# Cross attention with an image branch: the softmax factor moved into the exponent, and the split of the rest shared by ScalarE and GpSimd

## The chip, the cores and the metric

The kernel runs on one core of a Trainium2 chip. The metric is the device time of one execution in microseconds; lower is better. Engines are called TensorE (PE in the profile), VectorE (DVE), ScalarE (ACT), GpSimd (POOL) and SyncE (SP).

## The reference

B = 2, S = 2048, C = 640, 20 heads of 32, 154 context rows of which the last 4 are image rows.

```python
q = heads(hidden_states @ W_q)
k_t, v_t = heads(text_ehs @ W_k), heads(text_ehs @ W_v)
probs_t = softmax(einsum('bhsd,bhtd->bhst', q, k_t) * attn_scale)
text_out = einsum('bhst,bhtd->bhsd', probs_t, v_t)
k_ip, v_ip = heads(ip_ehs @ W_k_ip), heads(ip_ehs @ W_v_ip)
attn_scores = einsum('bhsd,bhnd->bhsn', q, k_ip) * attn_scale
qsem = l2norm(einsum('bhst,bte->bhse', probs_t, text_ehs))
sem = einsum('bhse,bne->bhsn', qsem, l2norm(ip_ehs))
probs_ip = softmax(attn_scores + 0.5 * sem) * spatial_mask
ip_out = einsum('bhsn,bhnd->bhsd', probs_ip, v_ip)
out = (text_out + ip_out) @ W_out + b_out + residual
```

## The kernel before

The 4096 rows are 32 tiles of 128. The heads are worked on in groups of four, so a tile has five steps, g = 0 to 4, and there are 160 groups. The first and the last pair of tiles of each batch are written out; the pairs between run in a hardware loop. Each engine has its own program with its own fixed order, and the engines meet only at semaphores. What one engine does late delays everything queued behind it on that engine.

The products are done in two f16 halves: a matrix is split into a high part (rounded to f16) and a low part (what is left), and three products of the four are summed. The high part is made by ScalarE and the low part by VectorE. To keep the low part in the range of f16, the values are multiplied by a power of two, for the exponentials `P_UP` = 2^14.

The 150 text columns of a head are 128 and a rest (22, taken as 32 columns). The 128 are transposed in f32 by TensorE and split from PSUM: `e_high` (ScalarE, a copy times 2^14) and `e_low` (VectorE, the same product less the high part). The rest is split before the transpose, in SBUF, by GpSimd in `split_rest`: L507 multiplies the f32 values by 2^14 into `rest_up`, L508 does it again with an f16 result (the high part), L511 subtracts the two. TensorE then transposes both f16 parts together (`transpose_rest`, L1275), and ScalarE copies them out of PSUM (`copy_rest`).

In step g, with group i, the orders are:
- TensorE: scores of group i + 1 (L1209), transposes of the exponentials of i (L1268), in step 0 also the last fifth of the next tile's queries, the main product of i - 1 (L1252, L1259), the transposes of the rest of i (L1275); then, by step, the transposes of the output rows (step 0, L1221, L1222), the output product (steps 1 to 3, L1233, L1235), the transposes of x (step 3) and the queries (step 4, L1197).
- ScalarE: in step 0 a copy of the queries, in step 4 one of x; `e_high` of i; `exps` of i + 1 (a copy of the image scores, then four exponentials, L718; TensorE's next step waits for the last one); `copy_rest` of i; `copy_stats` of i - 1, which waits for VectorE's `group_dots`; in step 0 `out_high`, in step 1 the squares of x (L616), in step 4 the four-way exponential `exp_ip` (L726).
- VectorE: `maxima` of i + 1 (L934, then the bias of the exponentials, L769); low parts of x, queries and output rows by step (`out_low`, L1013, in step 1); `e_low`; `group_dots` of i - 1 (L952); in step 1 `tail_a`; in step 4 `tail_b` (L981, L986, L990, L992) and `tail_c` (L998 to L1006), which belong to the image softmax of the tile before.
- GpSimd: `split_rest` of i; in step 1 the bias onto the residual (L496), in step 2 the scaling of x and of the text output (L450, L490), in steps 3 and 4 the inverse norms (L482).
- SyncE issues all the transfers.

Many of the copies and low parts go through two helpers, so that they carry the helper's line: ScalarE's `copy` is L609, VectorE's `low_part` L773.

Of the kernel before, what the change touches and what calls it, by code (L numbers as in the profile page):

```python
# [20 lines left out]

# [1 line left out]

# [8 lines left out]
ALU = mybir.AluOpType  # L32
AX_X = mybir.AxisListType.X

P = 128
# [9 lines left out]
def repeated(ap, axis, n):  # L45

    shape = list(ap.shape)
    shape[axis] = n
    return ap.broadcast_to(shape)


def xattn_program(nc, x, ctx, mask, w_q, w_k, w_v, w_k_ip, w_v_ip, w_out, b_out, out):
# [31 lines left out]
    with ExitStack() as stack:  # L84
        def sb(name, shape, dt=F32):
            return stack.enter_context(nc.sbuf_tensor(name, shape, dt))

        def sem(name):
            return stack.enter_context(nc.semaphore(name))
# [6 lines left out]
        ident16 = sb("ident16", [P, P], F16)  # L96
        minus_half = sb("minus_half", [P, HEADS])
        tiny = sb("tiny", [P, 1])
        p_up = sb("p_up", [P, 1])
        wq_hl = sb("wq_hl", [P, 2, CC, C], F16)  # L100
        wo_hl = sb("wo_hl", [P, 2, CC, C], F16)
        wv_hl = sb("wv_hl", [P, 2, B, C], F16)
# [63 lines left out]
        assert cut[0] <= cut_inputs  # L166
        e = part(P, NG, HG, T)
        e_rest = part(P, 2, 2, 2, 32, dt=F16)
        rest_up = part(P, 2, 2, 32)
        eT = part(P, 2, 2, HG * P, dt=F16)  # L170
        rT = part(P, 2, 2, P, dt=F16)
        stats = part(P, 2, HEADS, W_G)
# [31 lines left out]
        def F(k):  # L204
            return fac[:, k:k + 1]

        def N(k):
# [21 lines left out]
        xT_psum, xT_hi, xT_lo = (sem(n) for n in ("xT_psum", "xT_hi", "xT_lo"))  # L229

        q_psum, q_hi, q_lo = ([sem(n + "_0123"), sem(n + "_4")] for n in ("q_psum", "q_hi", "q_lo"))
        scores, max_ready, bias_ready, e_ready, rest_scaled, rest_hi, rest_lo = (
            sem(n) for n in ("scores", "max_ready", "bias_ready", "e_ready", "rest_scaled", "rest_hi",
                             "rest_lo"))
        eT_psum, rT_psum, eT_hi, eT_lo, rT_ready, prod, stats_ready, dots = (
            sem(n) for n in ("eT_psum", "rT_psum", "eT_hi", "eT_lo", "rT_ready", "prod", "stats_ready", "dots"))
        z_link, z_ready, text_ready, nsq_ready, ninv_ready, chain = (
# [77 lines left out]
        def known(n):  # L315
            return isinstance(n, int)
# [97 lines left out]
        def _(pool):  # L414
# [4 lines left out]
                                    ).then_inc(ident_ready, 1)  # L419
            nc.gpsimd.memset(minus_half[:], -0.5).then_inc(half_ready, 1)  # L420
            nc.gpsimd.memset(tiny[:], 1e-36).then_inc(half_ready, 1)
            nc.gpsimd.memset(p_up[:], 2.0 ** 14).then_inc(half_ready, 1)
            nc.gpsimd.memset(ip_pick[:], 0.0).then_inc(pick_ready, 1)
            for q in range(4):
                pool.wait_ge(pick_ready, 1 + q)
# [7 lines left out]
            pool.wait_ge(half_ready, 3)  # L433
            nc.gpsimd.tensor_tensor(ip_rn, ip_sqg, minus_half[0:B * NIP, 0:1], ALU.pow
                                    ).then_inc(ip_rn_ready, 1)

# [59 lines left out]
                nc.gpsimd.tensor_tensor(x_res[:, u, :], x_res[:, u, :], bias_sb[:], ALU.add  # L496
                                        ).then_inc(res_ready, 1)

            def split_rest(i, g):

                src = e[:, g, :, 0:32].rearrange("p (a h) t -> p a h t", a=2)
                up = repeated(repeated(repeated(p_up[:].rearrange("p (a h t) -> p a h t", a=1, h=1), 3, 32), 2, 2),
                              1, 2)
                pool.wait_ge(e_ready, i + 1)
                if not (known(i) and i < 1):
                    pool.wait_ge(rT_psum, i)
                nc.gpsimd.tensor_tensor(rest_up, src, up, ALU.mult).then_inc(rest_scaled, 1)  # L507
                nc.gpsimd.tensor_tensor(e_rest[:, :, HI], src, up, ALU.mult).then_inc(rest_hi, 1)  # L508
                pool.wait_ge(rest_scaled, i + 1)
                pool.wait_ge(rest_hi, i + 1)  # L510
                nc.gpsimd.tensor_tensor(e_rest[:, :, LO], rest_up, e_rest[:, :, HI], ALU.subtract  # L511
                                        ).then_inc(rest_lo, 1)

            for n, u, _b, _f in tiles(pool):
                for g in range(NG):
                    split_rest(n * NG + g, g)
                    if g == 1 and not before(n, 2):
                        residual(n - 2, u)
                    if g == 2 and loads_ahead(n):
                        unit_rows(n + 2, u)  # L520
                    if g == 2 and not before(n, 1):
                        text_part(n - 1, 1 - u)

                    last_tile = known(n) and n + 1 >= NT
                    if g == 2 and last_tile:
                        norm_inverse(n - 1, 0)
                        norm_inverse(n - 1, 1)
                    if g in (3, 4) and not before(n, 1) and not last_tile:
                        norm_inverse(n - 1, g - 3)
# [77 lines left out]
        def _(act):  # L607
            def copy(o, i, scale=1.0):
                return nc.scalar.activation(o, i, ACT.Copy, scale=scale)  # L609
# [77 lines left out]
            def e_high(i, par):  # L687

                act.wait_ge(eT_psum, i + 1)
                if not (known(i) and i < 2):  # L690
                    act.wait_ge(prod, i - 1)
                copy(eT[:, par, HI, :], ps[:, BANK_T, :], P_UP).then_inc(eT_hi, 1)

            def copy_rest(i, par):

                act.wait_ge(rT_psum, i + 1)
                copy(rT[:, par].rearrange("p a s -> p (a s)"),
                     ps[:, BANK_T + 1, 0:P].bitcast(F16)).then_inc(rT_ready, 1)

            def copy_stats(i, g, u):  # L700

# [31 lines left out]
                     ).then_inc(oT_hi, 1)  # L733

            exps(0, 0, 0, 0)
            for n, u, _b, _f in tiles(act):
                for g in range(NG):
                    i = n * NG + g
                    par = (u * NG + g) % 2
                    if g == 0 and not before(n, 1) and not (known(n) and n + 1 >= NT):  # L740
                        q_high(n + 1, 1 - u, 0)
                    if g == 4 and loads_ahead(n):
                        x_high(n + 2)
                    e_high(i, par)
                    if not (known(i) and i == NT * NG - 1):
                        beside = g == 0 and not before(n, 1) and not (known(n) and n + 1 >= NT)
                        exps(i + 1, 1 - par, (g + 1) % NG, u if g < NG - 1 else 1 - u,
                             (n + 1, 1 - u) if beside else None)
                    copy_rest(i, par)
                    if not (known(i) and i < 1):  # L750
                        copy_stats(i - 1, (g - 1) % NG, u if g >= 1 else 1 - u)
                    if g == 0 and not before(n, 2):
                        out_high(n - 2)
                    if g == 1 and loads_ahead(n):
                        row_squares(n + 2, u)
                    if g == (3 if known(n) and n + 1 >= NT else 4) and not before(n, 1):
                        exp_ip(n - 1)
# [7 lines left out]
        def _(dve):  # L765
# [46 lines left out]
            def factors(kind):  # L812
                if kind == "kT":
                    magnitude(N_CTX, 0, None, R_CTX)
                    link(ts(F(AF), F(R_CTX), 2.0 ** 9))
                    link(ts(F(GF), F(R_CTX), F(R_CTX)))
                    link(ts(F(GSC), F(GF), EPS * EPS * 2.0 ** -10))
                    link(ts(F(GSC), F(GSC), 1e-37, op0=ALU.max))
# [111 lines left out]
            def maxima(i, par, g, u):  # L930

                dve.wait_ge(scores, i + 1)
                src = ps[:, BANK_B:BANK_B + 2, 0:2 * TA].rearrange("p b (h t) -> p b h t", h=2)
                nc.vector.tensor_reduce(s_max[:, par, 0:HG].rearrange("p (b h) -> p b h", b=2),  # L934
                                        src[:, :, :, 0:T], axis=AX_X, op=ALU.max).then_inc(max_ready, 1)
                dve.wait_ge(max_ready, i + 1)


                ts(s_bias[:, par, :, 0:2], s_max[:, par, :].rearrange("p (b h) -> p b h", h=2),
                   row_c[:, u:u + 1], -1.0).then_inc(bias_ready, 1)  # L940

            def e_low(i, par):
                dve.wait_ge(eT_hi, i + 1)
                low_part(eT[:, par, LO, :], ps[:, BANK_T, :], P_UP, eT[:, par, HI, :]).then_inc(eT_lo, 1)

            def group_dots(i, g, u):

# [30 lines left out]
            def tail_b(n, u):  # L978

                dve.wait_ge(ninv_ready, 2 * n + 2)  # L980
                nc.vector.tensor_tensor(sem_raw, stats[:, u, :, W_A:W_Z],  # L981
                                        repeated(n_inv.rearrange("p (h a) -> p h a", a=1), 2, NIP), ALU.mult
                                        ).then_inc(chain, 1)
                dve.wait_ge(chain, n * CH + 2)
                dve.wait_ge(ip_kept_ready, n + 1)
                nc.vector.scalar_tensor_tensor(out=fused, in0=sem_raw, scalar=SEM_SCALE * 2.0 ** -14,  # L986
                                               in1=ip_kept, op0=ALU.mult, op1=ALU.add
                                               ).then_inc(chain, 1)
                dve.wait_ge(chain, n * CH + 3)
# [386 lines left out]
```

## Time and profile before

| | |
|---|---|
| runs | 829.43, 830.52, 831.67 us, median 830.52 |
| profiled execution | 833.82 us, its span 832.0 us |
| mean granted clock of TensorE | 0.977 |
| TensorE busy, share of the span | 92% |
| VectorE | 84% |
| ScalarE | 70% |
| GpSimd | 57% |
| instructions | 25662 |

The span runs from the first to the last instruction. Busy shares are means over a preparation of some 108 us, the main loop, and an end of some 30 us. An instruction's time begins before the one ahead of it on its engine has ended, as the engines are pipelined; so differences of starts say more than sums of durations.

### The profile page before, as it was taken

How to read it: one execution, taken by the hardware profiler on the slowest of the kernel's cores; microseconds unless marked ns; L12 is line 12 of the kernel's file. 1: busy time of each engine (PE TensorE's matmuls, PEld its weight loads, DVE VectorE, ACT ScalarE, POOL GpSimd, SP SyncE). 2: the span in 40 equal slices, each digit the busy share in tenths (PEclk: the TensorE clock that was granted, in tenths of full speed). 3: DMA queues.
4: the chain of work that ended last, by engine and by line, in shares of the span. 5: the costliest groups of instructions: out<-in, count | busy, mean ns of one | idle time of the engine just before them, and what ended most of it. 6: DMA issues, size and time to landing. Idle time of an engine off the chain costs nothing.

```text
span 832.0 us, 25662 instructions
## 1 busy us (share of the span) xinstructions
PE 766.7 (92%) x8509; PEld 658.1 (79%) x8509; DVE 695.3 (84%) x2584; ACT 580.3 (70%) x1593; POOL 475.1 (57%) x734
## 2 busy tenths in 40 slices
PE   4998648899999999999999999999999999999884
PEld 3666437788888888888888888888888888888772
DVE  5558858898999888989898999889888888889863
ACT  1126658777777777777777888777777787777730
POOL 1300024666666666666667666666666666666551
PEclk9999969999999999999999999999999999999997
DMA  8573121222222222222222222222222222222110
GB/s 317 205 200 132 29 80 24 64 78 79 77 75 76 76 76 76 77 79 79 79 81 81 81 81 81 71 64 72 63 79 77 76 76 76 76 76 59 53 33 32
DMA packets 49892, 70.10 MB, mean 84 GB/s; under 512 B 15320, under 2 KB 31720, under 8 KB 49840
## 3 DMA queue, kind: packets, MB, share of 16 engines
q1 hardware_dynamic: 49840, 69.45, 28.0%
q8 instruction: 28, 0.46, 0.2%
q14 instruction: 24, 0.20, 0.1%
HBM read 36.41 MB, written 10.49 MB: 56 GB/s over the span
## 4 chain that ended last, share of the span: by engine, by line
PE 74%; DVE 14%; SPq 4%; issue 4%; DMA 1%; ACT 1%; POOL 1%; POOLq 0%; DVEq 0%; ACTq 0%
PE ps L1197 15%; PE ps L1233 15%; PE ps L1252 14%; PE ps L1268 6%; PE ps L1209 5%; DVE area L934 4%; SPq L384 3%; DVE area L1013 3%; PE ps L1259 3%; PE ps L1235 3%; PE ps L1168 3%; PE ps L1221 2%; PE ps L1177 2%; PE ps L1185 2%; PE ps L1275 1%
## 5 line engine op out<-in xcount | busy, mean ns | idle before, releaser
L609 ACT ACTIVATE area<-ps 128x512 f16<-128x512 f32 (+7 forms) x624 | 275.8, 465 | 143.9 <-PE ps L1268 53.4
L718 ACT ACTIVATE area<-ps,area,row_c 128x150 f32<-128x150 f32 x640 | 257.6, 495 | 1.4
L1252 PE MATMUL ps<-t_main,area 128*128 128x187 f16 x1920 | 203.2, 246 | 2.6 <-ACT area L609 1.9
L507 POOL TENSOR_TENSOR area<-area,p_up 128x128 f32<-128x128 f32 x160 | 64.2, 401 | 206.8 <-ACT area L718 193.9
L934 DVE TENSOR_REDUCE area<-ps 128x4 f32<-128x600 f32 x160 | 125.1, 782 | 55.0 <-PE ps L1209 46.9
L1252 PEld LDWEIGHTS ps<-t_main,area 128*128 128x128 f16 x1920 | 157.2, 98 | 16.6 <-issue 10.5
L952 DVE CUSTOM_DVE_ANT_0 area<-ps,area 128x150 f32<-128x150 f32 x640 | 161.2, 308 | 9.4 <-PE ps L1259 9.2
L1233 PE MATMUL ps<-wo_hl,area 128*128 128x320 f16 x960 | 161.9, 303 | 6.5 <-DVE area L1013 5.8
L773 DVE SCALAR_TENSOR_TENSOR area<-ps,area 128x512 f16<-128x512 f32 (+2 forms) x256 | 158.8, 650 | 3.3 <-ACT area L609 1.5
L1197 PE MATMUL ps<-area,wq_hl 128*128 128x128 f16 x2400 | 145.7, 220 | 3.6 <-DVE area L773 3.6
L1197 PEld LDWEIGHTS ps<-area,wq_hl 128*128 128x128 f16 x2400 | 138.0, 98 | 7.8 <-issue 3.6
L482 POOL TENSOR_TENSOR area<-area,minus_half 128x10 f32<-128x10 f32 x64 | 125.2, 1957 | 7.6 <-DVE area L973 7.6
L1233 PEld LDWEIGHTS ps<-wo_hl,area 128*128 128x128 f16 x960 | 91.1, 99 | 43.1 <-DVE area L1013 11.8
L1268 PE MATMUL ps<-ident,area 128*128 128x128 f32 x640 | 97.3, 275 | 0.2 <-issue 0.2
L1209 PE MATMUL ps<-k_tab,area 128*128 128x154 f16 x640 | 69.5, 231 | 24.8 <-ACT area L718 9.6
L1259 PE MATMUL ps<-t_rest,area 128*128 128x118 f16 x640 | 86.5, 217 | 0.0
L511 POOL TENSOR_TENSOR area<-area 128x128 f16<-128x128 f32 x160 | 68.9, 431 | 22.9
L1209 PEld LDWEIGHTS ps<-k_tab,area 128*128 128x128 f16 x640 | 49.0, 98 | 38.2 <-issue 33.3
L1268 PEld LDWEIGHTS ps<-ident,area 128*128 128x128 f32 x640 | 68.9, 142 | 0.4 <-issue 0.4
L508 POOL TENSOR_TENSOR area<-area,p_up 128x128 f16<-128x128 f32 x160 | 65.4, 409 | 0.0
L1259 PEld LDWEIGHTS ps<-t_rest,area 128*128 128x128 f16 x640 | 58.1, 98 | 0.1
L1235 PE MATMUL ps<-wv_hl,area 128*128 128x320 f16 x192 | 57.9, 302 | 0.0
(111 smaller groups left out, 940.3 us busy)
## 6 DMA issues: line engine op xcount, KB each, us to landing
area<-area SPq DMA_DIRECT2D x512, 40.0 KB, 1.9
x_in<-in_x SPq DMA_DIRECT2D x32, 320.0 KB, 3.1
area<-in_x SPq DMA_DIRECT2D x32, 320.0 KB, 3.3
out<-area SPq DMA_DIRECT2D x32, 320.0 KB, 2.3
area<-in_L_xattn_W_k SPq DMA_DIRECT2D x2, 1280.0 KB, 10.4
area<-in_L_xattn_W_v SPq DMA_DIRECT2D x1, 2560.0 KB, 17.9
area<-in_L_xattn_W_k_ip SPq DMA_DIRECT2D x1, 2560.0 KB, 9.7
area<-in_L_xattn_W_v_ip SPq DMA_DIRECT2D x1, 2560.0 KB, 9.2
```

The costliest lines, as they stand in the source:

```text
L482: nc.gpsimd.tensor_tensor(n_inv[:, heads], n_sq[:, heads], minus_half[:, heads], ALU.pow).then_inc(ninv_ready, 1)
L609: return nc.scalar.activation(o, i, ACT.Copy, scale=scale)
L718: last = nc.scalar.activation(e[:, g, j, :], src, ACT.Exp, bias=s_bias[:, par, j // 2, j % 2:j % 2 + 1], scale=row_c[:, u:u + 1])
L773: return nc.vector.scalar_tensor_tensor(out=o, in0=i, scalar=f, in1=high, op0=ALU.mult, op1=ALU.subtract)
L934: nc.vector.tensor_reduce(s_max[:, par, 0:HG].rearrange("p (b h) -> p b h", b=2), src[:, :, :, 0:T], axis=AX_X, op=ALU.max).then_inc(max_r ...
L952: last = nc.vector.tensor_tensor_reduce(out=e[:, g, j, :], in0=ps[:, BANK_N + j // 2, lo:lo + T], in1=e[:, g, j, :], scale=1.0, scalar=0.0 ...
L1197: last = nc.tensor.matmul(ps_m[:, k * P:(k + 1) * P], wq_hl[:, w_part, c, k * P:(k + 1) * P], xT[:, x_part, c, :], start=(first and k in ( ...
L1209: last = nc.tensor.matmul(ps[:, BANK_B + j // 2, (j % 2) * TA:(j % 2 + 1) * TA], q_stack[:, u, j, g * P:(g + 1) * P], k_tab[:, j, b, g, :] ...
L1233: nc.tensor.matmul(dst, oT[:, o_part, c, :], wo_hl[:, w_part, c, cols], start=((o_part, w_part) == PASSES[0] and c == 0), stop=False)
L1252: nc.tensor.matmul(ps[:, BANK_N + pr, hh * W:(hh + 1) * W], eT[:, par, e_part, j * P:(j + 1) * P], t_main[:, t_part, b, g * HG + j, :], st ...
L1259: last = nc.tensor.matmul(dst, rT[:, par, pr, :], t_rest[:, t_part, b, 2 * g + pr], start=False, stop=(t_part == 1), skip_group_check=True)
L1268: last = nc.tensor.transpose(ps[:, BANK_T, j * P:(j + 1) * P], e[:, g, j, TR:T], ident[:])
```

## The change

The factor 2^14 of the exponentials is no longer a multiplication. The bias of the exponential gets log(2^14) added, so `e` itself is larger by 2^14. `maxima` writes the negated maximum, so that the second step of L769 is free for the addition. `e_high` copies without a factor, `e_low` is a plain subtraction. The high part of the rest is a copy on ScalarE, `rest_high`, of the next group, between `copy_rest` and `copy_stats`; GpSimd makes the low part with one subtraction, `rest_low`. The tiles `rest_up` and `p_up` go. Two constants follow from the larger `e`.

```diff
-            def split_rest(i, g):
-
-                src = e[:, g, :, 0:32].rearrange("p (a h) t -> p a h t", a=2)
-                up = repeated(repeated(repeated(p_up[:].rearrange("p (a h t) -> p a h t", a=1, h=1), 3, 32), 2, 2),
-                              1, 2)
-                pool.wait_ge(e_ready, i + 1)
-                if not (known(i) and i < 1):
-                    pool.wait_ge(rT_psum, i)
-                nc.gpsimd.tensor_tensor(rest_up, src, up, ALU.mult).then_inc(rest_scaled, 1)
-                nc.gpsimd.tensor_tensor(e_rest[:, :, HI], src, up, ALU.mult).then_inc(rest_hi, 1)
-                pool.wait_ge(rest_scaled, i + 1)
+            def rest_low(i, g):
+
                 pool.wait_ge(rest_hi, i + 1)
-                nc.gpsimd.tensor_tensor(e_rest[:, :, LO], rest_up, e_rest[:, :, HI], ALU.subtract
-                                        ).then_inc(rest_lo, 1)
+                nc.gpsimd.tensor_tensor(e_rest[:, :, LO], e[:, g, :, 0:32].rearrange("p (a h) t -> p a h t", a=2),
+                                        e_rest[:, :, HI], ALU.subtract).then_inc(rest_lo, 1)
...
-                copy(eT[:, par, HI, :], ps[:, BANK_T, :], P_UP).then_inc(eT_hi, 1)
+                copy(eT[:, par, HI, :], ps[:, BANK_T, :]).then_inc(eT_hi, 1)
...
+            def rest_high(i, g):
+
+                act.wait_ge(e_ready, i + 1)
+                if not (known(i) and i < 1):
+                    act.wait_ge(rT_psum, i)
+                copy(e_rest[:, :, HI], e[:, g, :, 0:32].rearrange("p (a h) t -> p a h t", a=2)).then_inc(rest_hi, 1)
...
             exps(0, 0, 0, 0)
+            rest_high(0, 0)
...
                     copy_rest(i, par)
+                    if not (known(i) and i == NT * NG - 1):
+                        rest_high(i + 1, (g + 1) % NG)
                     if not (known(i) and i < 1):
                         copy_stats(i - 1, (g - 1) % NG, u if g >= 1 else 1 - u)
...
-                                        src[:, :, :, 0:T], axis=AX_X, op=ALU.max).then_inc(max_ready, 1)
+                                        src[:, :, :, 0:T], axis=AX_X, op=ALU.max, negate=True
+                                        ).then_inc(max_ready, 1)
...
-                   row_c[:, u:u + 1], -1.0).then_inc(bias_ready, 1)
+                   row_c[:, u:u + 1], math.log(P_UP), op1=ALU.add).then_inc(bias_ready, 1)
...
-                low_part(eT[:, par, LO, :], ps[:, BANK_T, :], P_UP, eT[:, par, HI, :]).then_inc(eT_lo, 1)
+                nc.vector.tensor_tensor(eT[:, par, LO, :], ps[:, BANK_T, :], eT[:, par, HI, :], ALU.subtract
+                                        ).then_inc(eT_lo, 1)
...
-                nc.vector.scalar_tensor_tensor(out=fused, in0=sem_raw, scalar=SEM_SCALE * 2.0 ** -14,
+                nc.vector.scalar_tensor_tensor(out=fused, in0=sem_raw, scalar=SEM_SCALE * 2.0 ** -7,
```

## Rows read from the trace of the kernel before

**Rows 1.** Busy time by stretch: us of each engine, granted clock, DMA.
```profile
core 0: us, PE busy (x) PEld busy (x) DVE busy (x) ACT busy (x) POOL busy (x), PEclk, DMA share, GB/s
158.00:780.00 622.00, 611.50 (x7201) 539.10 (x7200) 557.80 (x2215) 489.62 (x1352) 417.46 (x633) 1.00 0.27 76
```

**Rows 2.** TensorE in order of time, steps 0 and 1 of one tile: start, duration.
```profile
608.85 0.43 PE L1209 MATMUL ps<-k_tab,area 128*128 128x154 f16 x4
...
612.68 0.43 PE L1209 MATMUL ps<-k_tab,area 128*128 128x154 f16 x4
```

**Rows 3.** VectorE in order of time, step 4 and step 0 of that tile.
```profile
606.88 0.36 DVE L981 TENSOR_TENSOR area<-area 128x80 f32<-128x80 f32 x1
607.27 0.32 DVE L986 SCALAR_TENSOR_TENSOR area<-area 128x80 f32<-128x80 f32 x1
...
607.90 0.27 DVE L992 TENSOR_TENSOR area<-area 128x80 f32<-128x80 f32 x1
...
609.65 0.77 DVE L934 TENSOR_REDUCE area<-ps 128x4 f32<-128x600 f32 x1
```

**Rows 4.** ScalarE in order of time, the same stretch; in brackets idle before.
```profile
606.50 0.79 ACT L609 ACTIVATE area<-ps 128x256 f16<-128x256 f16 x2
...
609.83 0.60 ACT L609 ACTIVATE area<-ps 128x512 f16<-128x512 f32 x1 [0.18 <-PE ps L1268]
610.46 0.27 ACT L609 ACTIVATE area<-ps,row_ip 128x16 f32<-128x16 f32 x1
...
611.33 1.21 ACT L718 ACTIVATE area<-ps,area,row_c 128x150 f32<-128x150 f32 x3
612.41 0.40 ACT L609 ACTIVATE area<-ps 128x256 f16<-128x256 f16 x1
613.04 1.49 ACT L609 ACTIVATE area<-ps 128x148 f32<-128x148 f32 x3 [0.22 <-DVE area L952]
```

**Rows 5.** GpSimd in order of time, the same stretch.
```profile
606.74 0.40 POOL L507 TENSOR_TENSOR area<-area,p_up 128x128 f32<-128x128 f32 x1 [0.61 <-ACT area L718]
...
607.64 0.43 POOL L511 TENSOR_TENSOR area<-area 128x128 f16<-128x128 f32 x1
...
612.62 0.40 POOL L507 TENSOR_TENSOR area<-area,p_up 128x128 f32<-128x128 f32 x1 [4.55 <-ACT area L718]
```

**Rows 6.** VectorE in order of time, step 4 and step 0 of another tile.
```profile
456.25 0.24 DVE L986 SCALAR_TENSOR_TENSOR area<-area 128x80 f32<-128x80 f32 x1
...
458.40 0.78 DVE L934 TENSOR_REDUCE area<-ps 128x4 f32<-128x600 f32 x1
```

**Rows 7.** GpSimd in order of time, step 4 of that other tile.
```profile
456.26 0.52 POOL L511 TENSOR_TENSOR area<-area 128x128 f16<-128x128 f32 x1
```

**Rows 8.** TensorE in order of time, steps 0 and 1 of that other tile.
```profile
457.80 0.43 PE L1209 MATMUL ps<-k_tab,area 128*128 128x154 f16 x4
...
461.36 0.43 PE L1209 MATMUL ps<-k_tab,area 128*128 128x154 f16 x4
```

**Rows 9.** Single lines of VectorE: duration in ns, least, median, most.
```profile
L981 DVE TENSOR_TENSOR area<-area x32: 241/357/1300, 152.6 to 812.6; 128x80 f32<-128x80 f32 x32
...
L992 DVE TENSOR_TENSOR area<-area x32: 241/266/1191, 153.5 to 815.7; 128x80 f32<-128x80 f32 x32
```

**Rows 10.** Groups by line and shape: busy us, mean ns, idle before.
```profile
L616 ACT ACTIVATE area<-x_in 128x640 f32<-128x640 f32 x32 | 23.3, 728 | 0.0
...
L726 ACT ACTIVATE area<-area 128x80 f32<-128x80 f32 x32 | 8.6, 269 | 37.1 <-DVE area L992 37.1
...
L773 DVE SCALAR_TENSOR_TENSOR area<-ps,area 128x512 f16<-128x512 f32 x192 | 128.9, 684 | 3.3 <-ACT area L609 1.5
...
L1013 DVE TENSOR_TENSOR area<-ps,area 128x768 f16<-128x768 f32 x32 | 30.4, 950 | 3.6 <-ACT area L609 3.6
```

**Rows 11.** Who waited for whom: us in total, times, longest.
```profile
ACT area L609 <- DVE area L952: 43.1, 126, 2.6
```

**Rows 12.** GpSimd in order of time at the start of the main loop.
```profile
114.78 0.39 POOL L507 TENSOR_TENSOR area<-area,p_up 128x128 f32<-128x128 f32 x1 [6.82 <-issue]
```

**Rows 13.** TensorE in order of time, the same stretch.
```profile
116.16 0.39 PE L1275 MATMUL ps<-ident,area 128*128 128x128 f16 x2 [3.29 <-POOL area L511]
```

More of the change, by code:

```diff
@@ L24 @@
+import math
 from contextlib import ExitStack
@@ L98, in xattn_program @@
         tiny = sb("tiny", [P, 1])
-        p_up = sb("p_up", [P, 1])
         wq_hl = sb("wq_hl", [P, 2, CC, C], F16)
@@ L168, in xattn_program @@
         e_rest = part(P, 2, 2, 2, 32, dt=F16)
-        rest_up = part(P, 2, 2, 32)
         eT = part(P, 2, 2, HG * P, dt=F16)
@@ L231, in xattn_program @@
         q_psum, q_hi, q_lo = ([sem(n + "_0123"), sem(n + "_4")] for n in ("q_psum", "q_hi", "q_lo"))
-        scores, max_ready, bias_ready, e_ready, rest_scaled, rest_hi, rest_lo = (
-            sem(n) for n in ("scores", "max_ready", "bias_ready", "e_ready", "rest_scaled", "rest_hi",
-                             "rest_lo"))
+        scores, max_ready, bias_ready, e_ready, rest_hi, rest_lo = (
+            sem(n) for n in ("scores", "max_ready", "bias_ready", "e_ready", "rest_hi", "rest_lo"))
         eT_psum, rT_psum, eT_hi, eT_lo, rT_ready, prod, stats_ready, dots = (
@@ L421, in _ @@
             nc.gpsimd.memset(tiny[:], 1e-36).then_inc(half_ready, 1)
-            nc.gpsimd.memset(p_up[:], 2.0 ** 14).then_inc(half_ready, 1)
             nc.gpsimd.memset(ip_pick[:], 0.0).then_inc(pick_ready, 1)
@@ L432, in _ @@
             pool.wait_ge(ip_guard, 1)
-            pool.wait_ge(half_ready, 3)
+            pool.wait_ge(half_ready, 2)
             nc.gpsimd.tensor_tensor(ip_rn, ip_sqg, minus_half[0:B * NIP, 0:1], ALU.pow
@@ L497, in residual @@
                                         ).then_inc(res_ready, 1)
-            def split_rest(i, g):
-                src = e[:, g, :, 0:32].rearrange("p (a h) t -> p a h t", a=2)
-                up = repeated(repeated(repeated(p_up[:].rearrange("p (a h t) -> p a h t", a=1, h=1), 3, 32), 2, 2),
-                              1, 2)
-                pool.wait_ge(e_ready, i + 1)
-                if not (known(i) and i < 1):
-                    pool.wait_ge(rT_psum, i)
-                nc.gpsimd.tensor_tensor(rest_up, src, up, ALU.mult).then_inc(rest_scaled, 1)
-                nc.gpsimd.tensor_tensor(e_rest[:, :, HI], src, up, ALU.mult).then_inc(rest_hi, 1)
-                pool.wait_ge(rest_scaled, i + 1)
+            def rest_low(i, g):
                 pool.wait_ge(rest_hi, i + 1)
-                nc.gpsimd.tensor_tensor(e_rest[:, :, LO], rest_up, e_rest[:, :, HI], ALU.subtract
-                                        ).then_inc(rest_lo, 1)
+                nc.gpsimd.tensor_tensor(e_rest[:, :, LO], e[:, g, :, 0:32].rearrange("p (a h) t -> p a h t", a=2),
+                                        e_rest[:, :, HI], ALU.subtract).then_inc(rest_lo, 1)
             for n, u, _b, _f in tiles(pool):
                 for g in range(NG):
-                    split_rest(n * NG + g, g)
+                    rest_low(n * NG + g, g)
                     if g == 1 and not before(n, 2):
@@ L816, in factors @@
                     link(ts(F(GF), F(R_CTX), F(R_CTX)))
-                    link(ts(F(GSC), F(GF), EPS * EPS * 2.0 ** -10))
-                    link(ts(F(GSC), F(GSC), 1e-37, op0=ALU.max))
+                    link(ts(F(GSC), F(GF), EPS * EPS * 2.0 ** -10 * P_UP))
+                    link(ts(F(GSC), F(GSC), 1e-37 * P_UP, op0=ALU.max))
                     link(ts(F(G2F), F(GF), 2.0 ** 5))
```

## The prediction

> **What bounds the kernel now.** I read the busy time by stretch first. From 158 to 780 us TensorE is busy 611.5 of 622 us at its full granted clock, VectorE 558, ScalarE 490, GpSimd 417 [rows 1]. TensorE sets the pace, and the change gives it no instruction more or less. So only the few tenths per tile in which TensorE waits can come or go. I looked for them with the chain of waits, which in each tile leaves TensorE between steps 0 and 1, and then in the instructions in order of time of that place, one engine after another.
>
> In the tile shown TensorE starts the scores of step 0 at 608.85 and those of step 1 at 612.68 [rows 2]. Step 1 cannot start before the exponentials: the last three of step 0 end at 611.33 + 1.21 = 612.54 [rows 4], and the scores follow 0.14 us later. The exponentials wait for VectorE's row maxima (L934), and these are late: at 609.65 [rows 3], 0.80 us after the scores that they read. They queue behind `tail_b` and `tail_c` of step 4, which begin with L981 at 606.88. In every other tile the lateness is larger still.
>
> How much of that lateness TensorE feels can be read from one tile that is different. There L934 starts 0.60 us after the scores (458.40 - 457.80) [rows 6, 8], and step 0 takes 461.36 - 457.80 = 3.56 us [rows 8], against 612.68 - 608.85 = 3.83 us at a lateness of 0.80 [rows 2, 3]. Less lateness of 0.20 gave 0.27 back. I take one for one.
>
> **What GpSimd does to VectorE there.** L981 ends at 606.88 + 0.36 = 607.24, 0.10 after the GpSimd multiply of 606.74 (end 607.14) [rows 3, 5]. L992 ends at 608.17, again 0.10 after a GpSimd operation, that of 607.64 (end 608.07) [rows 3, 5]. Over the 32 tiles L981 takes 241 ns at least and 357 in the median, L992 241 and 266 [rows 9]; L986 took 0.32 in this tile and 0.24 in the different one [rows 3, 6]. All three read two operands from SBUF. So a GpSimd operation under way holds them until it ends. In the different tile it was the other way: L986 started at 456.25, the GpSimd subtraction 10 ns later; L986 took its 0.24 us and the subtraction 0.52 in place of 0.43 [rows 5, 6, 7]. Who starts first goes first.
> The Trainium skill, page SBUF — State Buffer, section "SBUF: two separate sides", says that VectorE and GpSimd share one port pair as an exclusive lock, that a VectorE operation with two SBUF inputs and a GpSimd operation that reads SBUF compete for it, and that whoever starts first holds it for the whole instruction. The trace agrees, with the 0.10 and 0.24 us above.
>
> **The change, part by part.**
> 1. GpSimd loses two operations of 0.40 us per group (L507, L508) and keeps one of 0.43 [rows 5]. By itself that is off the path, but for the start: GpSimd's last operation for this group ends at 608.07, and the next work comes at 612.62 [rows 5]. What counts is where the remaining operation falls against L981, L986 and L992.
> 2. ScalarE gains `rest_high`, 128x128, f32 from SBUF to f16, 160 times. No such row exists. ScalarE reads of SBUF took 0.27 us for 80 columns and 0.73 for 640 [rows 10]. On that line 128 columns are 0.31 us; the two rows are its bounds, and I take 0.31. As ScalarE's instructions start 0.10 to 0.13 before the one ahead ends (612.41 against 612.54 [rows 4]), it occupies some 0.2 us, 32 us in all. It stands between `copy_rest` and `copy_stats`. There ScalarE already waits for VectorE: `copy_rest` ends at 612.41 + 0.40 = 612.81, `copy_stats` starts at 613.04 after 0.22 idle [rows 4]; that wait is 43.1 us in 126 places, 0.34 each [rows 11]. The wait covers it. If the cover were gone, `copy_stats`, `out_high` and then `out_low` would be late, and TensorE's output product with them. Where ScalarE has no wait, in the first tile, I charge 0.3 us in all.
> 3. VectorE's `e_low` turns from a scale-and-subtract with one operand in PSUM into a plain subtract of the same 512 columns. The present form took 684 ns for 512 columns; the plain subtract of `out_low` took 950 for 768 [rows 10]. By columns alone the latter is 633 ns for 512; and it can't be more than its own 950. With a fixed part equal in both forms the two rows differ by 1.04 ns per column, as two sizes of one operation could, so I take 684, no difference; the ends are -0.05 us and +0.27. I do the same with the negated maxima, the added logarithm in an operation that already had two steps, and the constants, and cost them at nothing. The values are larger by 2^14, which no duration here depends on.
> 4. The race in step 4. `copy_rest` and `copy_stats` together run from 606.50 for 0.79; with 0.40 to 0.43 for the first it ends near 606.92 [rows 4]. `rest_high` starts 0.10 before, at 606.82, and ends near 607.13. GpSimd starts 0.08 after ScalarE's end (612.62 against 612.54 [rows 4, 5]), so `rest_low` comes at about 607.21. VectorE: L981 finds the port free and ends at 606.88 + 0.24 = 607.12, and L986 starts 0.03 later, as before, at 607.15 [rows 3]. So VectorE is first, by some 60 ns. L986 takes 0.24 and ends at 607.39. `rest_low` is stretched to at most 0.52 and ends by 607.72. L992 starts 0.31 after L986's end, as before [rows 3], at 607.70, and even if held it is done at its own time, 607.94. Gain: 0.12 + 0.08 + 0.03 = 0.22 to 0.23 us per tile.
> The Trainium skill, page ScalarE: Activation LUTs, section "What ACT_TABLE_LOAD costs", gives 186 ns and 0.833 ns per column for an activation without pointer operands, and 93 ns of overlap. An estimate from it is 0.29 us for `rest_high`; `rest_low` would then come within 20 ns of my time.
> 5. How much reaches TensorE. The first copy of the scores starts at 610.46; it can't start before `e_high` is nearly through (609.83 + 0.60, less 0.13, is 610.30 [rows 4]). So in such a tile 0.16 to 0.22 comes through; I take 0.19. Steps 4 with `tail_b` that are followed by a step 0: 30. 30 x 0.19 = 5.7 us.
> 6. The start. TensorE waits 3.29 us, until 116.16, for the first split. GpSimd began it at 114.78 after 6.82 us of "issue", not for its data [rows 12, 13]. One operation in place of three saves two of 0.40 us, 0.8 once, on the path. If GpSimd's late start goes away too, up to 3 us; if it grows by as much as it shrinks, nothing.
>
> Sum: -5.7 - 0.8 + 0.3 = -6.2 us. The profiled execution took 833.8 us (span 832.0 and 1.8 around it), so 827.6; the median of the runs is 3.3 lower, 830.5, and goes to 824.3.
>
> **The rivals.**
> - GpSimd wins the race. If `rest_high` is 0.07 us shorter than I think (then about 0.24, less than the 80-column row, so a shorter start-up would have to help), `rest_low` starts before L986 and holds it until about 607.67, 0.08 later than now; L992 is then free, and ends 0.04 later than now. 30 x 0.04 = +1.2, with the start's -0.8: 830.9, no change. A margin of 60 ns between three engines is thin; half the tiles lost would give 827.6. This is what the lock described above by the SBUF page does when the other side is first.
> - VectorE is earlier but TensorE doesn't feel it, because ScalarE (which has `e_high` to do) or TensorE's own order is the bound in nearly every tile. Only the start remains: 829.7. Against it: the tile with 3.56 us.
> - Slower: `rest_high` isn't covered. It decides from the point where it occupies more than the 0.22 us of waiting plus 0.1 of overlap [rows 4]. Reads with four short runs of 32 could be slower than the two rows of long ones. At 0.15 us too long per tile on the path through `copy_stats`, `out_high` and `out_low`: 30 x 0.15 = +4.5, less 0.8: 834.2. For it: ScalarE's step 0 is nearly full, and `out_low` starts close behind `out_high`. Against: 0.34 of waiting on the mean.
> - That the change doesn't do what it says can't be: the two multiplies are gone.
>
> **How the numbers follow.** Forecast, 824.3, own range 822 to 827: 0.58. GpSimd wins in nearly all tiles: 0.17. TensorE doesn't feel it: 0.10. Slower: 0.10. The other 0.05 is a larger gain at the start. A change of 0.3%, 2.5 us, is about what a measurement of this kernel can tell from none. Faster than 828.0: the first, the last, and a small part of the mixed cases, 0.63. Slower than 833.0: 0.09. The rest 0.28. For 8 in 10 the range must take in the lost race: 822 to 831.5.
>
> **What would show it.** L981, L986 and L992 near 241 ns in the median; the GpSimd subtraction of step 4 stretched to about 0.5 us; L934 of step 0 some 0.58 us after its scores in the tile shown, no longer 0.80; step 0 at 3.6 us; `copy_stats` still behind VectorE and not behind `rest_high`; the first wait for GpSimd 2.5 us. If L986 is at 0.4 or more, the race was lost. If VectorE's three are short and step 0 is still 3.8, the step from VectorE to TensorE was wrong. If `out_low` waits for ScalarE, the cover was.

## The result, and the profile after

The changed kernel takes 828.03 us in the median of 14 runs (826.27 to 829.63), the kernel before 832.5 in 14 runs of the same chips (829.43 to 833.36): a ratio of 0.9946, 95% interval 0.9936 to 0.9957. It is faster by 4.5 us. 824.3 was forecast, on the base of 830.5 shown then: 6.2 us faster, so the gain came out at 0.7 of the forecast. The profiled execution of the changed kernel took 828.43 us, its span 826.6.

The tile that was shown of before, in the changed kernel. VectorE in order of time (start, duration in us), to be held against [rows 3]; L932 is what L934 was:

```profile
603.32 0.24 DVE L981 TENSOR_TENSOR area<-area 128x80 f32<-128x80 f32 x1
603.59 0.24 DVE L986 SCALAR_TENSOR_TENSOR area<-area 128x80 f32<-128x80 f32 x1
603.86 0.24 DVE L990 TENSOR_REDUCE area<-area 128x20 f32<-128x80 f32 x1
604.13 0.24 DVE L992 TENSOR_TENSOR area<-area 128x80 f32<-128x80 f32 x1
...
605.87 0.78 DVE L932 TENSOR_REDUCE area<-ps 128x4 f32<-128x600 f32 x1
```

GpSimd in the same stretch, against [rows 5]; L499 is the one subtraction that is left:

```profile
603.64 0.47 POOL L499 TENSOR_TENSOR area<-area 128x128 f16<-128x128 f32 x1 [1.51 <-ACT area L597]
```

TensorE, the scores of steps 0 and 1, against [rows 2]:

```profile
605.29 0.43 PE L1209 MATMUL ps<-k_tab,area 128*128 128x154 f16 x4
...
608.89 0.43 PE L1209 MATMUL ps<-k_tab,area 128*128 128x154 f16 x4
```

L986 starts at 603.59, 0.05 before GpSimd at 603.64, and takes its 0.24; GpSimd is stretched to 0.47. L990, which reads only one operand from SBUF, takes 0.24 us (to 604.10) although GpSimd's subtraction, which reads SBUF, runs until 604.11. From L981's start to L992's end it is 1.05 us, where it was 608.17 - 606.88 = 1.29. L932 comes 605.87 - 605.29 = 0.58 us after the scores, where it was 0.80, and step 0 takes 608.89 - 605.29 = 3.60 us, where it was 3.83. All 32 tiles, against [rows 9], as least, median and largest time in ns:

```profile
L981 DVE TENSOR_TENSOR area<-area x32: 233/236/831, 152.7 to 808.1; 128x80 f32<-128x80 f32 x32
...
L986 DVE SCALAR_TENSOR_TENSOR area<-area x32: 241/241/1467, 153.3 to 809.0; 128x80 f32<-128x80 f32 x32
...
L992 DVE TENSOR_TENSOR area<-area x32: 241/241/365, 153.8 to 810.7; 128x80 f32<-128x80 f32 x32
```

ScalarE in step 4 and at the end of step 0 of the same tile, against [rows 4]. `rest_high` is the row `area<-area 128x128`:

```profile
602.93 0.43 ACT L597 ACTIVATE area<-ps 128x256 f16<-128x256 f16 x1
603.20 0.37 ACT L597 ACTIVATE area<-area 128x128 f16<-128x128 f32 x1
...
608.62 0.40 ACT L597 ACTIVATE area<-ps 128x256 f16<-128x256 f16 x1
608.88 0.34 ACT L597 ACTIVATE area<-area 128x128 f16<-128x128 f32 x1
609.29 1.49 ACT L597 ACTIVATE area<-ps 128x148 f32<-128x148 f32 x3
```

In step 0 `copy_stats` starts at 609.29, 0.27 us after the end of `copy_rest` (609.02), where it was 0.23: the new copy lies in the gap. The groups of the whole run, and the list of waits (total us, times, longest), against [rows 10, 11]:

```profile
L597 ACT ACTIVATE area<-area 128x128 f16<-128x128 f32 x160 | 54.7, 342 | 0.0
...
L943 DVE TENSOR_TENSOR area<-ps,area 128x512 f16<-128x512 f32 x160 | 109.5, 685 | 3.2 <-ACT area L597 1.5
```

```profile
ACT area L597 <- DVE area L952: 17.6, 39, 3.0
```

ScalarE's wait for VectorE's `group_dots` fell from 43.1 to 17.6 us; most of what the 160 copies take came out of it. `e_low` costs the same 685 ns as before. At the start, against [rows 12, 13], GpSimd:

```profile
115.89 0.41 POOL L499 TENSOR_TENSOR area<-area 128x128 f16<-128x128 f32 x1 [7.17 <-issue]
```

and TensorE:

```profile
116.35 0.39 PE L1275 MATMUL ps<-ident,area 128*128 128x128 f16 x2 [2.74 <-POOL area L499]
```

Three operations became one, but GpSimd's wait that isn't for data grew from 6.82 to 7.17 us. TensorE's wait fell by 0.55 us, from 3.29 to 2.74.

One tile in the middle of the changed kernel's run lost the race by itself. VectorE, GpSimd and TensorE there:

```profile
517.11 0.24 DVE L981 TENSOR_TENSOR area<-area 128x80 f32<-128x80 f32 x1
517.38 0.48 DVE L986 SCALAR_TENSOR_TENSOR area<-area 128x80 f32<-128x80 f32 x1
...
519.90 0.77 DVE L932 TENSOR_REDUCE area<-ps 128x4 f32<-128x600 f32 x1
```

```profile
517.35 0.42 POOL L499 TENSOR_TENSOR area<-area 128x128 f16<-128x128 f32 x1 [1.51 <-ACT area L597]
```

```profile
519.08 0.43 PE L1209 MATMUL ps<-k_tab,area 128*128 128x154 f16 x4
...
522.93 0.43 PE L1209 MATMUL ps<-k_tab,area 128*128 128x154 f16 x4
```

GpSimd started at 517.35, 0.03 before L986. L986 took 0.48, L932 came 0.82 after the scores and step 0 took 3.85 us: the whole gain of that tile was gone.

### The profile page after: what moved, and what is told of

It is laid out like the page before. It is cut to its first block, busy times and chain, and to the rows that moved or that the text cites. A ratio compares the mean times of both kernels' runs of the same rounds, so it can differ in the third digit from the quotient of the medians.

```text
span 826.6 us, 25341 instructions
## 1 busy us (share of the span) xinstructions
PE 764.6 (92%) x8509; PEld 659.2 (80%) x8509; DVE 687.2 (83%) x2584; ACT 604.6 (73%) x1753; POOL 353.3 (43%) x413
## 4 chain that ended last, share of the span: by engine, by line
PE 68%; DVE 21%; issue 4%; SPq 3%; ACT 2%; DMA 1%; DVEq 0%; POOL 0%; ACTq 0%
PE ps L1233 16%; PE ps L1252 13%; PE ps L1197 12%; PE ps L1268 5%; PE ps L1209 5%; DVE area L932 4%; DVE area L1013 3%; PE ps L1235 3%; DVE area L952 3%; PE ps L1259 3%; SPq L382 2%; DVE area L771 2%; PE ps L1185 2%; PE ps L1168 2%; PE ps L1177 2%
## 5 line engine op out<-in xcount | busy, mean ns | idle before, releaser
L499 POOL TENSOR_TENSOR area<-area 128x128 f16<-128x128 f32 x160 | 68.3, 427 | 330.1 <-ACT area L597 322.6
L932 DVE TENSOR_REDUCE area<-ps 128x4 f32<-128x600 f32 x160 | 125.0, 781 | 56.4 <-PE ps L1209 49.2
L943 DVE TENSOR_TENSOR area<-ps,area 128x512 f16<-128x512 f32 x160 | 109.5, 685 | 3.2 <-ACT area L597 1.5
L771 DVE SCALAR_TENSOR_TENSOR area<-ps,area 128x640 f16<-128x640 f32 (+2 forms) x96 | 56.6, 591 | 0.0
L597 ACT ACTIVATE area<-area 128x128 f16<-128x128 f32 x160 | 54.7, 342 | 0.0
```

What stands on the lines that cost most here:

```text
L943: nc.vector.tensor_tensor(eT[:, par, LO, :], ps[:, BANK_T, :], eT[:, par, HI, :], ALU.subtract).then_inc(eT_lo, 1)
```

## The experiments

All times are medians; each ratio is against runs of the kernel before on the same chip, with its 95% interval. Those runs have medians of 832.8 us for e1 to e4, 832.5 for e5 and o1 to o3, and 832.1 for b; so two kernels of different groups are better compared by their ratios and by their traces than by the column of times. The last column is the time from L981's start to L992's end in the median tile; the one before it is the time of 28 tiles, from the scores of step 0 of tile 2 to those of step 0 of tile 30. Both are worked out from the traces.

| kernel | us | ratio | 28 tiles, us | L981 to L992, us |
|---|---|---|---|---|
| before | 832.5 | 1 | 606.1 | 1.29 |
| changed | 828.0 | 0.9946 [0.9936, 0.9957] | 600.9 | 1.06 |
| e1 | 835.7 | 1.0037 [1.0016, 1.0058] | 608.7 | 1.39 |
| e2 | 830.7 | 0.9977 [0.9962, 0.9992] | 606.0 | 1.26 |
| e3 | 831.4 | 0.9968 [0.9949, 0.9987] | 603.5 | 1.18 |
| e4 | 827.7 | 0.9927 [0.9903, 0.9950] | 600.9 | 1.06 |
| e5 | 828.2 | 0.9937 [0.9917, 0.9957] | 601.4 | 1.06 |
| o1 | 824.7 | 0.9895 [0.9876, 0.9914] | 600.9 | 1.06 |
| o2 | 820.9 | 0.9857 [0.9836, 0.9879] | 597.2 | |
| o3 | 819.4 | 0.9840 [0.9824, 0.9856] | 597.2 | |
| b | 840.0 | 1.0092 [1.0067, 1.0118] | 618.2 | |

(o2, o3 and b have L981 to L992 elsewhere in the order.)

**e1: the exponents alone, the high part stays with GpSimd.**

```diff
 # GpSimd
...
+                pool.wait_ge(e_ready, i + 1)
+                if not (known(i) and i < 1):
+                    pool.wait_ge(rT_psum, i)
+                nc.gpsimd.tensor_tensor(e_rest[:, :, HI], src, up, ALU.mult).then_inc(rest_hi, 1)
                 pool.wait_ge(rest_hi, i + 1)
...
 # ScalarE
-            rest_high(0, 0)
...
-                    if not (known(i) and i == NT * NG - 1):
-                        rest_high(i + 1, (g + 1) % NG)
```

`up` is 1.0 here, so that the multiply only rounds to f16.

> The factor is in the exponent, but the high part of the rest stays with GpSimd: one multiply by 1 (f16 result) and the subtraction, two operations of 0.40 and 0.43 us; ScalarE has no rest_high. Theory A (who starts first at the port shared by VectorE and GpSimd): the multiply starts 0.14 us ahead of L981 as before, so L981 stays near 357 ns, and the subtraction comes within 20 ns of L986's start. If VectorE is first there, the three operations end 0.1 us earlier than before and the time is near 829.5 on the scale where before is 832.5; if GpSimd is first, L986 is held to 0.45 us or more, L992 ends 0.2 us later than before, and the time is 835 or more. Theory B (VectorE slows with the amount of GpSimd work, whatever the order): half of the gain, 830.3. Theory C (the gain is the simpler forms of the exponents, not GpSimd): the whole gain, 828.

GpSimd has 0.4 us less to do per group than before, and the kernel is slower than before, by 0.4%. VectorE and GpSimd in step 4 of the same tile:

```profile
607.66 0.35 DVE L987 TENSOR_TENSOR area<-area 128x80 f32<-128x80 f32 x1
608.05 0.46 DVE L992 SCALAR_TENSOR_TENSOR area<-area 128x80 f32<-128x80 f32 x1
```

```profile
607.51 0.40 POOL L506 TENSOR_TENSOR area<-area,p_up 128x128 f16<-128x128 f32 x1 [1.04 <-ACT area L722]
607.99 0.42 POOL L508 TENSOR_TENSOR area<-area 128x128 f16<-128x128 f32 x1
```

The multiply holds the first operation, and the subtraction starts at 607.99, 0.06 before the second (608.05), which takes 0.46. This is theory A's second case, with 835.7 us for its "835 or more"; but the three operations end 0.10 us later than before (1.39 against 1.29), not the 0.2 that I expected. The amount of work (B) and the simpler exponents (C) both fail: they forecast a gain.

**e2: `rest_high` ahead of `copy_rest`.**

```diff
-                    copy_rest(i, par)
                     if not (known(i) and i == NT * NG - 1):
                         rest_high(i + 1, (g + 1) % NG)
+                    copy_rest(i, par)
```

> The changed kernel with rest_high issued before copy_rest, not after it. Same work on every engine; only the time at which GpSimd's subtraction comes moves, by some 0.25 us. Theory A (who starts first): the subtraction comes 0.1 us after L981's start in place of 0.33, so ahead of L986 (0.27), L986 goes from 241 to about 350 ns, the three operations end 0.11 us later, and the time is 3 us above the changed kernel, near 831. Theory B (the amount of GpSimd work): no difference, 828. Theory C (ScalarE's cover): copy_rest is 0.24 us later, which shows in ScalarE only.

The same work in another order, and 2.7 us more than the changed kernel by the medians, 2.6 by the ratios. VectorE and GpSimd:

```profile
605.06 0.23 DVE L981 TENSOR_TENSOR area<-area 128x80 f32<-128x80 f32 x1
605.32 0.45 DVE L986 SCALAR_TENSOR_TENSOR area<-area 128x80 f32<-128x80 f32 x1
```

```profile
605.25 0.42 POOL L499 TENSOR_TENSOR area<-area 128x128 f16<-128x128 f32 x1 [1.51 <-ACT area L597]
```

GpSimd's subtraction is 0.07 us ahead of L986 and not 0.05 behind it, and L986 takes 0.45. The 28 tiles are back at 606.0, the time of before; the 1.8 us by which the whole is faster than before lie at the start and the end. I had put the subtraction at 0.1 us after L981's start and L986 at 0.35; they were 0.2 and 0.45.

**e3: the changed kernel and one more GpSimd multiply of SBUF, and e4: a memset there.**

```diff
 # e3
+                pool.wait_ge(e_ready, i + 1)
...
+                nc.gpsimd.tensor_tensor(rest_up, src, up, ALU.mult).then_inc(rest_scaled, 1)
+                pool.wait_ge(rest_scaled, i + 1)
                 pool.wait_ge(rest_hi, i + 1)
```

```diff
 # e4
+                pool.wait_ge(e_ready, i + 1)
...
+                nc.gpsimd.tensor_tensor(spot[:], tiny[:], tiny[:], ALU.add).then_inc(spot_done, 1)
+                nc.gpsimd.memset(fill[:], 0.0).then_inc(rest_scaled, 1)
+                pool.wait_ge(spot_done, i + 1)
+                pool.wait_ge(rest_scaled, i + 1)
                 pool.wait_ge(rest_hi, i + 1)
```

> The changed kernel and one more multiply of 0.40 us on GpSimd (the same reads and size as the first one before, its result not used), at the same place as before, ahead of the subtraction. Theory A: L981 is held to about 357 ns again, L986 then starts at 0.39 us after L981's start and finds the subtraction (from 0.33 to 0.75) under way, so it takes 0.45 us; L992 ends 0.3 us later than in the changed kernel and about 0.1 later than before: 835 on the scale where before is 832.5. Theory B (amount): half of what was gained is lost, 830.3.

> The changed kernel and, at the place of that multiply, a one-column addition (0.19 us) and a memset of 200 columns (about 0.25 us) on GpSimd, which writes SBUF and reads nothing. Engine time on GpSimd as with the multiply, but while L981 runs (0 to 0.24) GpSimd only writes. If only an operation that reads SBUF holds VectorE's two-operand operations, L981 stays at 236 ns and the time is that of the changed kernel, 828, within 1 us. If any GpSimd operation does, L981 is held to 0.36 us or more and the time is 831 or above.

e3 lost part of the gain: 3.4 us of the 4.5 by the medians, 1.8 by the ratios, and 2.6 of 5.2 in the 28 tiles. L981's counterpart was held to 0.36, as expected. But 835 was wrong: the subtraction came in the same hundredth as the second operation and VectorE won:

```profile
605.84 0.36 DVE L993 TENSOR_TENSOR area<-area 128x80 f32<-128x80 f32 x1
606.23 0.24 DVE L998 SCALAR_TENSOR_TENSOR area<-area 128x80 f32<-128x80 f32 x1
```

```profile
605.70 0.40 POOL L508 TENSOR_TENSOR area<-area,p_up 128x128 f32<-128x128 f32 x1 [0.98 <-ACT area L725]
606.23 0.52 POOL L511 TENSOR_TENSOR area<-area 128x128 f16<-128x128 f32 x1
```

I had left out that the subtraction must first wait for the end of the multiply (606.10) and starts 0.13 after it. The time alone doesn't decide between the theories here: theory B's 830.3 is nearer to 831.4 than theory A's 835. The rows decide for A, with e1 and e3 side by side: both have a multiply and the subtraction on GpSimd, of the same sizes, and 0.06 us in the start of the subtraction makes 1.39 or 1.18 us of VectorE's part, and 5.2 us over 28 tiles.

e4 is the time of the changed kernel, and its 28 tiles are within 0.1 us of it. The memset was writing during all of the first operation, which took 0.24:

```profile
604.01 0.24 DVE L992 TENSOR_TENSOR area<-area 128x80 f32<-128x80 f32 x1
```

```profile
603.87 0.19 POOL L505 TENSOR_TENSOR spot<-tiny 128x1 f32<-128x1 f32 x1 [0.96 <-ACT area L724]
604.00 0.27 POOL L506 MEMSET fill<- 128x200 f32 x1
```

The one-column addition reads SBUF and ends at 604.06, but it shows nothing: an operation held by it would end 0.10 later, at 604.16, before its own end. So the GpSimd operation that only writes did not hold VectorE's operation with two SBUF operands, and the ones of e1 to e3 that read SBUF did. The Trainium skill, page SBUF — State Buffer, section "SBUF: two separate sides", makes the same distinction; the rows of e3 and e4 agree. No other GpSimd operation without reads than this memset was tried. e4 also speaks against theory B: more GpSimd work, and no loss.

**e5: `rest_high` twice on ScalarE.**

```diff
                 copy(e_rest[:, :, HI], e[:, g, :, 0:32].rearrange("p (a h) t -> p a h t", a=2)).then_inc(rest_hi, 1)
+                copy(fill[:], e[:, g, :, 0:32].rearrange("p (a h) t -> p a h t", a=2)).then_inc(rest_scaled, 1)
```

> The changed kernel with rest_high done twice on ScalarE (the second copy goes to a tile that nothing reads): another 0.34 us of ScalarE per group, between copy_rest and copy_stats. Theory A (ScalarE's wait for VectorE covers what stands there, 0.34 us on the mean before): the second copy uses up the rest of the cover, about 0.1 to 0.15 us per step 0 comes through to out_high and e_high, +2 to +4 us, 830 to 832. Theory B (ScalarE has room everywhere): no difference, 828. Theory C (ScalarE's rest_high already costs what it takes): +0.24 x 160 = far above 835.

828.2: no difference. The cover is deeper than the rival "slower" and my expectation had it. ScalarE there:

```profile
610.22 0.40 ACT L599 ACTIVATE area<-ps 128x256 f16<-128x256 f16 x1
610.48 0.34 ACT L599 ACTIVATE area<-area 128x128 f16<-128x128 f32 x1
610.68 0.34 ACT L599 ACTIVATE fill<-area 128x128 f16<-128x128 f32 x1
610.89 1.50 ACT L599 ACTIVATE area<-ps 128x148 f32<-128x148 f32 x3
```

Starts are 0.20 us apart, whatever the 0.34 of one copy: two of them take 0.41, and `copy_stats` starts 0.67 us after `copy_rest`, as in the changed kernel (609.29 - 608.62) and 0.04 later than before (613.04 - 612.41, [rows 4]). 28 tiles cost 0.5 us more.

**o1: the end. o2: less ahead of the maxima. o3: both.** o1 lets GpSimd's last operations wait until VectorE's are through:

```diff
+            pool.wait_ge(diff_ready, NT - 1)
             residual(NT - 2, 0)
             norm_inverse(NT - 1, 0)
             norm_inverse(NT - 1, 1)
+            pool.wait_ge(diff_ready, NT)
             text_part(NT - 1, 1)
+            pool.wait_ge(pip_ready, NT)
             residual(NT - 1, 1)
```

> The changed kernel; at the very end GpSimd's last residuals and the last text product wait until VectorE's two-operand operations (L981, L986, and the product of L1006) are through. In the changed kernel's trace L986 takes 1.47 us and then L981 0.83 and L986 again over 1 us at the end, held by GpSimd operations of 1.3 and 1.5 us. If the port's order is the cause there too, 2 to 3 us go: 825 to 826. If the end is set by something else, no difference.

824.7, 3.3 us less than the changed kernel by the medians, 4.2 by the ratios, and a little better than the 825 to 826 expected. In the traces the stretch from the scores of step 0 of tile 30 to the last instruction falls from 71.1 to 66.9 us. VectorE and GpSimd at the end of the changed kernel, and the same operations of o1:

```profile
808.10 0.83 DVE L981 TENSOR_TENSOR area<-area 128x80 f32<-128x80 f32 x1
808.97 1.45 DVE L986 SCALAR_TENSOR_TENSOR area<-area 128x80 f32<-128x80 f32 x1
```

```profile
807.56 1.28 POOL L487 TENSOR_TENSOR area<-area 128x640 f32<-128x640 f32 x1
808.79 1.53 POOL L493 TENSOR_TENSOR area<-area,bias_sb 128x640 f32<-128x640 f32 x1
```

```profile
807.05 0.24 DVE L984 TENSOR_TENSOR area<-area 128x80 f32<-128x80 f32 x1
807.33 0.24 DVE L989 SCALAR_TENSOR_TENSOR area<-area 128x80 f32<-128x80 f32 x1
```

```profile
808.20 1.27 POOL L487 TENSOR_TENSOR area<-area 128x640 f32<-128x640 f32 x1 [1.17 <-DVE area L995]
```

A wait that is added made the kernel faster: GpSimd's 1.3 us and 1.5 us operations no longer get in first.

o2 takes work out of VectorE's queue ahead of the maxima of step 0:

```diff
 # GpSimd
-                    if g in (3, 4) and not before(n, 1) and not last_tile:
-                        norm_inverse(n - 1, g - 3)
+                    if g == 3 and not before(n, 1) and not last_tile:
+                        norm_inverse(n - 1, 0)
+                        norm_inverse(n - 1, 1)
 # ScalarE: exp_ip of step 4 ahead of copy_stats
 # VectorE
+                    if g == 4 and not before(n, 1) and not last_tile:
+                        tail_b(n - 1, 1 - u)
                     e_low(i, par)
...
-                    if g == tail_step and not before(n, 1):
+                    if g == 3 and last_tile:
                         tail_b(n - 1, 1 - u)
-                    if g == 4 and loads_ahead(n):
-                        row_factors(n + 2, u)
+                    if g == 2 and not before(n, 1) and not last_tile:
+                        row_factors(n + 1, 1 - u)
```

> The changed kernel with less work for VectorE ahead of step 0's maxima: tail_b stands before e_low in step 4, both inverse norms are made in step 3, exp_ip stands before copy_stats, and the three row factors (0.40 us) are made in step 2 of the next tile. The lateness of L934 after the scores (0.94 and 0.56 us in the changed kernel, by turns) should fall by 0.4 to the least value seen, 0.47: 0.4 and 0.1 us per tile by turns, 15 x 0.5 = 7 us, times 0.85 (what came through so far): 822. If TensorE or ScalarE takes over as the bound in step 0, 825 or more.

> The two reorderings above together: the gains add, 819 to 820, if the end and the tiles are separate places.

820.9 and 819.4; o3 is the fastest kernel of this case, 1.6% under the kernel before. The tile of o3:

```profile
603.42 0.78 DVE L939 TENSOR_REDUCE area<-ps 128x4 f32<-128x600 f32 x1 [0.25 <-PE ps L1218]
...
607.98 0.96 DVE L1020 TENSOR_TENSOR area<-ps,area 128x768 f16<-128x768 f32 x1
```

```profile
602.95 0.43 PE L1218 MATMUL ps<-k_tab,area 128*128 128x154 f16 x4
...
606.48 0.43 PE L1218 MATMUL ps<-k_tab,area 128*128 128x154 f16 x4
```

The maxima now wait for TensorE (0.47 us after the scores' start) and not TensorE for them; step 0 takes 3.53 us. `out_low` (L1020) comes 1.50 us after the scores of step 1, where it was 1.42: in o3's trace ScalarE's `out_high` ends at 607.94, and `out_low`, which needs it, starts 0.04 us later. Over the 28 tiles of o2 the steps 0 take 5.9 us less than in the changed kernel and the steps 1 take 1.8 us more. That later `out_low` is what makes the steps 1 longer fits these numbers, but no run tests it.

So o2's 820.9 is near the expected 822 partly by luck: the 28 tiles gave 3.7 us where about 6 were expected, as step 1 took part of it back, and 2.7 us came in the stretch from tile 30 to the end, which I had not counted. The gains of o1 and o2 (3.3 and 7.1 us) add up to 10.4; o3 has 8.6, inside its expectation of 819 to 820.

**b: the kernel before, with both reorderings.**

> The kernel before (three GpSimd operations, 2^14 as a multiplier) with the two reorderings of o3_both: tail_b ahead of e_low, both inverse norms in step 3, the row factors in another step, the end's order. Theory A (the change was worth only what it took out of the collisions on the shared port): in this order the three operations run 1 us earlier than GpSimd's split, so nothing is left to gain, and the time is that of o3_both and at most 1 us above it (the start): 819.4 to 820.5. Theory B (GpSimd's lighter load is worth something by itself, also elsewhere): 2 us or more above o3_both, 821.5 to 825.

Both theories fell, A by 19 us and B by 15: 840.0, slower than the kernel before. With both inverse norms in step 3, GpSimd's three operations of step 4 come too late. The two norms (L482) hold GpSimd until 612.53, and the split begins at 612.49; TensorE waits for its last operation (L511):

```profile
608.65 3.88 POOL L482 TENSOR_TENSOR area<-area,minus_half 128x10 f32<-128x10 f32 x2
```

```profile
613.97 0.28 PE L1284 MATMUL ps<-ident,area 128*128 128x128 f16 x2 [0.84 <-POOL area L511]
```

```profile
PE ps L1284 <- POOL area L511: 24.3, 32, 3.4
```

TensorE waits 24.3 us for them in all. Over the 28 tiles b takes 21.0 us more than o3, all of it in the steps 4; its steps 0 to 3 are as long as those of o3 to 0.2 us, as theory A had it. With one operation instead of three there is room. So the change is worth 0.5% in the old order and 2.5% in the new one, where all that it is worth in the tiles is this room in step 4. An order of the kernel before with the norms elsewhere was not tried, nor were the two reorderings one by one. The one at the end does not need the change: from the scores of step 0 of tile 30 to the last instruction b takes 65.3 us, o3 65.1 and the kernel before 71.3.

## Why the prediction was right, and where its sizes were off

1. What bounds the kernel, and that the lateness of step 0's maxima is what counts: right. Of the 28 tiles the steps 0 became 5.5 us shorter, and the other steps 0.3 longer. Over before, e2, e3, e1 and the changed kernel the 28 tiles follow the time from L981 to L992: (608.7 - 600.9) us for (1.39 - 1.06) us x 28 = 9.2 is 0.84 of it passed on. I had 0.19 of 0.22, which is 0.86. In the tile shown more came through than the 0.16 to 0.22 of part 5: step 0 is 0.23 us shorter (3.83 to 3.60) for 0.22 less lateness.
2. Who starts first: right, and shown four times (the changed kernel, its lost tile, e1, e2), where the order flips within some 0.1 us. The margin was 0.05 us, forecast 0.06. That it came so near was luck: `rest_high` took 0.37 us in that tile, 0.06 longer than forecast, and started 0.16 us before the end of `copy_rest` (603.36), 0.06 earlier than forecast. The two errors cancelled, and each is as large as the margin itself. The 0.17 for the lost race was a fair price: two of the 28 tiles lost it (the other at 152.73, where L981 itself took 0.50 us), and e2 lost it in nearly all by the order of two copies.
3. `rest_high`: 0.34 us on the mean, forecast 0.31, inside its bounds; it occupies 0.20. The estimate of 0.29 us that the prediction worked out from the Trainium skill's figures was lower still; the measurement decides. The copy was covered, as said. e5 shows that twice as much is covered too: two copies occupy 0.41 us, more than the 0.32 at which I let the rival "slower" begin, and cost 0.5 us in 28 tiles.
4. `e_low` and the other forms on VectorE at nothing: right, 685 ns against 684.
5. Per tile: forecast 30 x 0.19 = 5.7 us. Measured 606.1 - 600.9 = 5.2 us in 28 tiles, 0.19 each. Right.
6. The start: forecast 0.8, measured 0.55 in TensorE's wait. The term was mis-sized: the start of GpSimd's first operation isn't fixed in time. Its wait before it grew by 0.35 us. That wait also differs between kernels with the same single subtraction (7.22 us in o1, 6.88 in o2, with TensorE waiting 2.77 and 2.44), so the 0.35 need not come from the change. The 0.3 us charged for the first tile was not found by itself: from the scores that open the loop to step 0 of tile 2 the kernel gained 0.6 us. The prices of the rivals had left that charge out.
7. The sum against the measured gain. 6.2 forecast, 5.4 us between the two profiled spans (832.0 and 826.6), 4.5 between the medians. Of the 5.4: 5.2 from the tiles, 0.6 from the start of the loop up to tile 2, 0.3 from tile 30 to the end; and the scores that open the loop start at 108.52 us, where they were at 107.77, so the preparation, in which the change alters next to nothing, took 0.75 of it back. Between e2 and before, equal in the tiles, the medians differ by 1.8 us, so differences of this size outside the tiles come and go between builds; what makes them wasn't settled. The last 0.9 between spans and medians lies within the runs' own scatter.
8. Not seen: that the end of the kernel holds the same collision in its most expensive form. Its numbers stood in the rows (L981 at most 1300 ns, L992 1191 [rows 9]), read for their medians alone. It was worth 3.3 us by the medians (o1).

## What to carry to other kernels

Where VectorE has operations with two SBUF operands on the path, list the GpSimd operations that read SBUF around them, with starts to the hundredth: the side that starts first decides, and here a lighter GpSimd can be slower (e1) and an added wait on it faster (o1). Read the largest durations too, not only the medians. A gain that hangs on 0.05 us between two engines should be made safe by order, as in o2, before it is counted. And a change is priced in its present order only: look for reorderings beside it. Here two of them together were worth another 8.6 us, about twice the change; the one in the tiles needed the room that the change made (b), the one at the end did not.

## What the runs showed of the hardware

- When a GpSimd operation that reads SBUF was under way first, a VectorE operation on two SBUF operands (80 columns, 0.24 us alone) ended 0.10 us after GpSimd's end, in 279 cases in the eleven traces (0.09 to 0.10 us), with GpSimd operations of 0.40 to 1.56 us; that is less than the 0.24 it takes alone. When VectorE was first by up to 0.06 us, its operation kept its 0.24, and GpSimd's subtraction took 0.46 to 0.53 in place of 0.42 to 0.43.
- A GpSimd memset under way cost VectorE nothing (e4), and GpSimd's subtraction cost nothing to L990, which has one SBUF operand (0.24 us, 603.86 in the changed kernel).
- The start decides finely. With both in the same hundredth of a microsecond (e3, 606.23) VectorE won; to the nanosecond it was 2 ahead there. Over the eleven traces GpSimd won whenever it started 11 ns or more before VectorE, and lost the one time it was 10 ns before.
- ScalarE's copies of 128 columns from SBUF take 0.34 us each and start 0.20 us apart (e5).
- GpSimd's inverse norm, a power of 10 columns (L482, two in 3.88 us in b), takes 1.96 us, more than its 1.28 us for a product of 640 columns.
